# A two-layer gated attention and expert kernel: the first layer's opening reordered, TensorE's waits made finer, the last layer's closing reordered

## Chip, cores and metric

One core of one Trainium2 chip. The metric is device time in microseconds (us) of the slowest core, here the only one, for one execution of the program. The kernel before takes 2208.9 us, the median of 3 runs (2208.14 to 2209.47).

## The reference

The input x is 4 x 1024 tokens of width 512, the context 4 x 64 tokens. Everything is float32. Cut to what matters:

```python
x = x + tanh(g_xattn[0]) * xattn0(layernorm(x), ctx)            # 16 heads of 32, causal mask, 64 keys
x = x + tanh(g_ffn[0])   * experts(layernorm(x))                # shared MLP + one of two experts per token, hidden 2048
x = x + tanh(g_xattn[1]) * xattn1(layernorm(x), ctx)            # 16 heads of 32, biases, no mask
x = x + tanh(g_ffn[1])   * last(layernorm(x))                   # (y - mean(y)) * rsqrt(var(y) + 1e-5) * ln_g + ln_b
```

For these shapes the last term comes out as a normalisation of the normalised x: with m and v the mean and variance of a row of x, its scale is rsqrt(v + eps) times rsqrt(v / (v + eps) + eps), followed by gain and bias rows.

## The kernel before

**Stages.** One program runs attention layer 0, the expert layers (function `mlp`) and attention layer 1 (`final` is true for it), each on the five engines TensorE (PE), VectorE (DVE), ScalarE (ACT), GpSimd (POOL) and SyncE (SP, which issues the loads and stores). Both layers are the function `attention`. The tokens are 8 tiles (NT) of 512, each of 4 groups of 128 (SUB, the index i). Exact products are made from a high and a low half of each operand: `product3` (L115 to L117) issues three matmuls for one product. So each tile that TensorE makes in a PSUM bank is copied twice: ScalarE writes the high half (`hi_half`, L583 to L586), then VectorE the low half (`lo_half`, L723, L729), which counts up the semaphore `free` and so gives the bank back.

**Order.** It is written out by hand in lists of "uses" of a bank. A use's number k sets its bank; a use waits until the use four before it is free. `OPENING` lists the uses before the first step. In layer 0 they are XT_0 (x tile 0 transposed, 4), KEY (4), QT (queries, 4), XT (x tile 1 transposed, 4), VALUE (2). XT_0 goes to the two pair banks (`PAIRS_4`), in which later the scores are made; all others, keys among them, take the four single banks in turn. After this TensorE makes the scores of the four groups (`scores`, L891 and following), VectorE subtracts the row maximum (`softmax_shift`, L706, L708), ScalarE takes the exponential (L569), VectorE sums and takes the reciprocal (`softmax_sum`, L713, L717), and GpSimd multiplies (`normalise`, L428). `FULL_STEP` lists a step for one tile: QT (queries of the next tile), TURN (8 transpositions of the probabilities, L993), PV (4 products with the values), XT (x of the tile after the next, transposed), OUT (4 output products, one for each group). Scores of the next tile are made between these (`PRODUCED`), and tables give the places at which VectorE and ScalarE do the softmax of the next tile (`SCORES`, `EXPONENT`, `SUM`) and the statistics and normalisation of x (`STATS`, `NORM`). An entry whose use isn't in the step's list moves to the next use that is (`placed`, L234). The last but one step of layer 1 has no XT (`NO_XT_STEP`, `PENULT`); the last step of each layer also has no QT (`LAST_STEP`).

**Waits of TensorE that matter.** PV a waits for both low halves of the transpositions 2a and 2a + 1 before its first matmul; the first OUT waits for the low half of PV 3, and so for all four PV. The first query in the opening has one wait before each of its four parts, and, as every use of QT, one for `free` at k - 3, which is 5 for it: the first key's low half.

**Last normalisation (layer 1).** After each OUT, VectorE adds the product to the residual `res` (`residual`, L760), takes statistics (`last_stats`, L768) and, once per tile, mean and variance (`last_mean`, L774). GpSimd makes scale and shift in nine small operations (`last_norm_scale`, L451 to L459), ScalarE applies them (`last_norm`, L576) in the next step, at the places in `LAST_NORM`; entries at QT 3 and PV 0 land, in the last step, before the copy of TURN 2 and of PV 0. GpSimd multiplies by the gain row, adds the bias row (`last_norm_affine`, L467, four groups at once) and adds into the residual (L498), and SP stores the tile. For the very last tile VectorE does the last three operations, group by group (`last_output`, L781, L783, L785), and SP stores each group.

**Loads.** SP issues its queue in order. In layer 0 x tile 2 is loaded in step 0, after a wait for the stores of the keys and values (`kv_stored`), since keys and values lie where later `heads_t` is written. `load_k` copies keys into block-diagonal pairs, after `free` has reached the last key.

## Time and profile before

| what | value |
|---|---|
| profiled execution | 2208.77 us |
| its span (first to last instruction) | 2207.1 us |
| mean granted TensorE clock | 0.99 |
| median of 3 runs | 2208.9 us |
| busy in the span: TensorE, weight loads | 2139.8, 1790.6 us |
| busy: VectorE, ScalarE, GpSimd | 1008.1, 902.9, 908.1 us |

The same by stage, in us of the span (busy time of each engine, and the granted clock, where 1.00 is 2.4 GHz and 0.50 is 1.2 GHz):

| stretch | stage | length | TensorE | VectorE | ScalarE | GpSimd | clock |
|---|---|---|---|---|---|---|---|
| 0 to 68 | layer 0, opening | 68 | 53.4 | 44.6 | 31.7 | 20.4 | 0.95 |
| 68 to 332 | layer 0, steps | 264 | 262.9 | 228.1 | 125.1 | 70.0 | 0.99 |
| 332 to 362 | layer 0, last step | 30 | 26.9 | 14.5 | 11.6 | 10.0 | 1.00 |
| 362 to 1838 | expert layers | 1476 | 1470.3 | 415.5 | 563.4 | 570.8 | 1.00 |
| 1838 to 1893 | layer 1, opening | 55 | 41.9 | 40.8 | 24.6 | 13.3 | 0.94 |
| 1893 to 2144 | layer 1, steps | 251 | 250.3 | 228.6 | 132.3 | 185.0 | 0.99 |
| 2144 to 2207 | layer 1, the end | 63 | 34.2 | 36.0 | 14.2 | 38.5 | 0.85 |

How to read it: matmuls are pipelined and their ends are modelled, so "busy" says that matmuls were under way. A stage in which TensorE is busy all the time is bound by it, and only there does its length in matmuls set the time. In the others one looks for what TensorE waited for. In the rows further down, a line of the timeline gives start, duration, engine, line of the kernel, operation, output and inputs, how many were merged into the row (x4), and in brackets the idle time of that engine just before, and who ended it.

### The profile page before, as it was taken

To read this page: it belongs to the slowest core of one execution; us is meant where nothing else is said; L and a number is where in the kernel's file an instruction comes from. 1 tells how busy PE (TensorE), PEld (TensorE's weight loads), DVE (VectorE), ACT (ScalarE), POOL (GpSimd) and SP (SyncE) were. 2 spreads that over 40 slices of the span, in tenths; PEclk is the share of its full clock that TensorE was granted. 3 is DMA by queue.
4 is the path that set the end of the run, shared out by engine and by line. 5 is a ranking of instruction groups with operands and counts; after the bars stand their busy time and mean duration, and the time that the engine had idled before them with its cause. 6 is when DMAs were issued, how large, how long until landed. Compare 5 with 4: busy or idle time off the path is not lost. (4 is left out here: it accounts for less than half of the span.)

```text
span 2207.1 us, 28964 instructions
## 1 busy us (share of the span) xinstructions
PE 2139.8 (97%) x10334; PEld 1790.6 (81%) x10334; DVE 1008.1 (46%) x1688; ACT 902.9 (41%) x1346; POOL 908.1 (41%) x797
## 2 busy tenths in 40 slices
PE   7999999999999999999999999999999997999994
PEld 6888887888888888887788888888888886788883
DVE  5888885323233233331222222312222126999985
ACT  4454443423222222232444444444444454455552
POOL 2312233400000000006566575675665761478785
PEclk9999999999999999999999999999999999999998
DMA  6223234222020120213444343443443446022312
GB/s 213 79 63 118 69 129 143 68 77 77 0 76 19 57 76 0 76 57 68 139 134 149 104 158 105 147 154 104 145 142 102 154 145 232 25 63 87 100 50 70
DMA packets 113220, 219.01 MB, mean 99 GB/s; under 512 B 36584, under 2 KB 37625, under 8 KB 112892
## 3 DMA queue, kind: packets, MB, share of 16 engines
q1 hardware_dynamic: 103964, 191.30, 27.5%
q0 software_dynamic: 9184, 26.76, 3.5%
q8 instruction: 44, 0.72, 0.1%
q14 instruction: 28, 0.23, 0.0%
HBM read 177.10 MB, written 39.88 MB: 98 GB/s over the span
## 5 line engine op out<-in xcount | busy, mean ns | idle before, releaser
L1235 DVE TENSOR_TENSOR ml_h<-pair,ml_h 128x512 fp32r<-128x512 f32 (+1 forms) x272 | 183.7, 676 | 965.4 <-ACT pair L1384 965.1
L1384 ACT ACTIVATE ml_h<-pair,ml_b 128x512 fp32r<-128x512 f32 (+1 forms) x272 | 184.1, 677 | 861.6 <-PE pair L117 861.6
L115 PE MATMUL bank<-ml_w,ml_h 128*128 128x512 f32 x1056 | 415.1, 393 | 5.7 <-DVE ml_h L1235 5.6
L117 PE MATMUL pair<-xt,ml_w 128*128 128x512 f32 (+1 forms) x1088 | 416.5, 383 | 0.0
L116 PE MATMUL pair<-xt,ml_w 128*128 128x512 f32 (+1 forms) x1088 | 416.5, 383 | 0.0
L115 PE MATMUL pair<-xt,ml_w 128*128 128x512 f32 (+1 forms) x1088 | 416.4, 383 | 0.0
L116 PE MATMUL bank<-ml_w,ml_h 128*128 128x512 f32 x1056 | 411.9, 390 | 0.0
L117 PE MATMUL bank<-ml_w,ml_h 128*128 128x512 f32 x1056 | 411.6, 390 | 0.0
L1227 POOL TENSOR_TENSOR ml_w<-ml_stage,ml_w 128x1024 fp32r<-128x1024 f32 x160 | 384.5, 2403 | 0.0
L116 PEld LDWEIGHTS pair<-xt,ml_w 128*128 128x128 f32 x1088 | 204.4, 188 | 40.7
L115 PEld LDWEIGHTS pair<-xt,ml_w 128*128 128x128 f32 x1088 | 204.4, 188 | 40.5
L115 PEld LDWEIGHTS bank<-ml_w,ml_h 128*128 128x128 f32 x1056 | 198.7, 188 | 47.1 <-DVE ml_h L1235 6.7
L117 PEld LDWEIGHTS pair<-xt,ml_w 128*128 128x128 f32 x1088 | 204.4, 188 | 39.8
L117 PEld LDWEIGHTS bank<-ml_w,ml_h 128*128 128x128 f32 x1056 | 198.7, 188 | 41.7
L116 PEld LDWEIGHTS bank<-ml_w,ml_h 128*128 128x128 f32 x1056 | 198.7, 188 | 39.7
L428 POOL TENSOR_TENSOR a_prob<-a_prob,a_inv 128x1024 f32<-128x1024 f32 x64 | 121.6, 1906 | 240.1 <-DVE a_inv L717 240.1
L1280 POOL TENSOR_TENSOR ml_rstd<-ml_mean_var,eps 128x4 f32<-128x4 f32 x16 | 3.2, 200 | 500.8 <-DVE ml_mean_var L1412 500.8
L1231 ACT ACTIVATE ml_w<-ml_stage 128x1024 fp32r<-128x1024 f32 x160 | 169.7, 1061 | 30.2 <-DMA ml_stage<-w_all 30.2
L1384 ACT ACTIVATE pair<-pair,ml_b 128x512 f32<-128x512 f32 (+1 forms) x272 | 174.3, 641 | 0.0
L1226 POOL TENSOR_TENSOR ml_b<-ml_stage,zero 128x1 f32<-128x1 f32 x160 | 45.4, 284 | 310.7 <-ACT ml_w L1231 310.0
L115 PE MATMUL bank<-xt,a_wq 128*128 128x512 f32 x256 | 103.4, 404 | 5.3 <-issue 4.2
L115 PE MATMUL bank<-a_wo,a_heads_t 128*128 128x512 f32 x256 | 104.2, 407 | 3.6 <-DVE a_heads_t L729 3.6
(183 smaller groups left out, 3332.6 us busy)
## 6 DMA issues: line engine op xcount, KB each, us to landing
ml_stage<-w_all SPq DMA_DIRECT2D x160, 512.5 KB, 3.6
x_tiles<-x SPq DMA_DIRECT2D x22, 1024.0 KB, 6.1
a_res<-x SPq DMA_DIRECT2D x16, 1024.0 KB, 7.9
ml_other<-w_all SPq DMA_DIRECT2D x32, 256.5 KB, 5.9
ml_res<-x SPq DMA_DIRECT2D x8, 1024.0 KB, 5.6
x1s<-ml_res SPq DMA_DIRECT2D x8, 1024.0 KB, 4.3
x<-a_res SPq DMA_DIRECT2D x7, 1024.0 KB, 4.4
out<-a_res SPq DMA_DIRECT2D x7, 1024.0 KB, 4.5
```

Of the source, the lines that this page charges most:

```text
L115: pe.matmul(out, w[0], x[1], start=start, stop=False)
L116: pe.matmul(out, w[0], x[0], start=False, stop=False)
L117: return pe.matmul(out, w[1], x[0], start=False, stop=stop)
L428: pool.tensor_tensor(prob[:, par, i], prob[:, par, i], inv[:, i, :].unsqueeze(2).to_broadcast([P, HEADS, KEYS]), ALU.mult).then_inc(prob_r ...
L1226: pool.tensor_tensor(b1[:, j:j + 1], stage[:, ring, 2 * D:WCOL], zero[:, 0:1], ALU.add)
L1227: pool.tensor_tensor(w_hl[j][:, 1], stage[:, ring, 0:2 * D], w_hl[j][:, 0].bitcast(F32), ALU.subtract).then_inc(w_ready, 1)
L1231: act.activation(w_hl[j][:, 0], stage[:, ring, 0:2 * D], ACT.Copy).then_inc(w_split, 1)
L1235: dve.tensor_tensor(h_hl[:, j % 2, 1, 0:n], hid_bank[j % 2][:, 0:n], h_hl[:, j % 2, 0, 0:n].bitcast(F32), ALU.subtract).then_inc(hid_ready, 1)
L1280: pool.tensor_tensor(rstd[:, :], mean_var[:, :, 1], eps[:, :], ALU.add).then_inc(rstd_done, 1)
L1384: last = act.activation(dst, hid_bank[j % 2][:, 0:n], ACT.Relu, bias=b1[:, j:j + 1])
```

## The change

- Layer 0's opening: keys go to the pair banks and XT_0 to the single banks. VectorE makes the keys' low halves before the statistics of tile 1, and the low halves of the value weights between the queries'; ScalarE copies the first two queries before it normalises tile 1. TensorE makes the scores of groups 0 and 1 before the two values, those of 2 and 3 after them; the softmax on ScalarE and VectorE is interleaved with the values' copies. SP loads x tile 2 once XT_0 is made, ahead of `load_k`; the first step has no such load, and ScalarE waits for `kv_stored` before its first copy to `heads_t`.
- All steps of both layers: PV waits for each of its two transpositions before the part that reads it; the first OUT waits for each PV before the part that reads it.
- Layer 1: scale and shift take five operations, with the scale as (v (1 + eps) + eps^2)^-0.5. `LAST_NORM` moves ahead, to QT 1, QT 2, QT 3 and PV 0; in the last step `LATE_NORM` places it at TURN 5, 6, 7 and PV 2.
- Layer 1's last but one step: VectorE finishes the softmax of the last tile before the first residual.
- Layer 1's last step: the gain for the last but one tile is multiplied by VectorE, group by group (`GAIN`), in place of GpSimd. Statistics follow each residual at once, mean and scale are made in three parts (groups 0 and 1, 2, 3), and the bias row is added to a copy of the residual (`res_b`) ahead of time, so that each last output takes two operations. Two constants are made at the start.

The diff, cut:

```diff
+    F_LINKS = SUB + 1
+    ALL_SCALED = 2 * (NT - 2) + SUB + 1
+    PARTS = [slice(0, 2), slice(2, 3), slice(3, 4)]
+    IN_PAIRS = XT_0 if final else KEY
+    def open_bank(kind, a):
+        return PAIRS_4[a] if kind == IN_PAIRS else bank[(OPENING.index((kind, a)) + BANK_0) % 4][:, :]
...
-    LAST_NORM = {(QT, 3): (0,), (PV, 0): (1,), (TURN, 5): (2,), (TURN, 6): (3,)}
+    LAST_NORM = {(QT, 1): (0,), (QT, 2): (1,), (QT, 3): (2,), (PV, 0): (3,)}
+    LATE_NORM = {(TURN, 5): (0,), (TURN, 6): (1,), (TURN, 7): (2,), (PV, 2): (3,)}
+    GAIN = {(TURN, 7): (0,), (PV, 1): (1,), (PV, 2): (2,), (PV, 3): (3,)}
...
             load_weight(wo_raw, wo, w_in[1])
+            sp.wait_ge(full, FIRST_DONE)
+            sp.dma_start(x[:, 0], xv[2]).then_inc(x_loaded[0], 16)
             sp.wait_ge(cleared, 2)
             sp.wait_ge(free, KEYS_DONE)
             load_k(sp, 0)
...
-            if s.has_w:
+            if s.has_w and (final or not (isinstance(s.u, int) and s.u == 0)):
                 sp.wait_ge(full, s.use - 8)
...
+        def last_norm_scale(t, groups, links, before):
+
+            pool.wait_ge(f_chain, links)
...
+            pool.tensor_tensor(f_var[:, groups], f_mv[:, groups, 1], core.one_eps[:, groups],
+                               ALU.mult).then_inc(f_done, 1)
+            pool.wait_ge(f_done, before + 1)
+            pool.tensor_tensor(f_var[:, groups], f_var[:, groups], core.eps_eps[:, groups],
+                               ALU.add).then_inc(f_done, 1)
+            pool.wait_ge(f_done, before + 2)
+            pool.tensor_tensor(f_scale[:, groups], f_var[:, groups], minus_half[:, groups],
+                               ALU.pow).then_inc(f_done, 1)
+            pool.wait_ge(f_done, before + 3)
+            pool.tensor_tensor(f_shift[:, groups], f_mv[:, groups, 0], f_scale[:, groups],
+                               ALU.mult).then_inc(f_done, 1)
+            pool.wait_ge(f_done, before + 4)
+            pool.tensor_tensor(f_shift[:, groups], zero[:, groups], f_shift[:, groups],
+                               ALU.subtract).then_inc(f_ready, 1)
...
-            pool.wait_ge(f_normed, SUB * (t + 1))
-            for r, op in ((1, ALU.mult), (2, ALU.add)):
-                if r == 2:
-                    pool.wait_ge(f_scaled, 2 * t + 1)
-                pool.tensor_tensor(normed[:], normed[:],
-                                   rows[:, r, :].unsqueeze(1).to_broadcast([P, SUB, D]),
-                                   op).then_inc(f_scaled, 1)
+            if isinstance(t, int) and t == NT - 2:
+                done = 2 * t + SUB
+            else:
+                done = 2 * t + 1
+                pool.wait_ge(f_normed, SUB * (t + 1))
+                pool.tensor_tensor(normed[:], normed[:], rows[:, 1, :].unsqueeze(1).to_broadcast([P, SUB, D]),
+                                   ALU.mult).then_inc(f_scaled, 1)
+            pool.wait_ge(f_scaled, done)
+            pool.tensor_tensor(normed[:], normed[:], rows[:, 2, :].unsqueeze(1).to_broadcast([P, SUB, D]),
+                               ALU.add).then_inc(f_scaled, 1)
+            pool.wait_ge(f_scaled, done + 1)
...
-            last_norm_scale(NT - 1)
+            for n, groups in enumerate(PARTS):
+                last_norm_scale(NT - 1, groups, F_LINKS * (NT - 1) + (3, 5, 7)[n], 4 * (NT - 1 + n))
...
+            if isinstance(t, int) and t == NT - 1:
+                act.wait_ge(f_ready, t + max(i, 1))
+            elif i == 0:
                 act.wait_ge(f_ready, t + 1)
-                if not (isinstance(t, int) and t == 0):
-                    act.wait_ge(out_ready, SUB * t)
+            if i == 0 and not (isinstance(t, int) and t == 0):
+                act.wait_ge(out_ready, SUB * t)
             act.activation(normed[:, i], res[:, par, i], ACT.Identity,
                            bias=f_shift[:, i:i + 1], scale=f_scale[:, i:i + 1]).then_inc(f_normed, 1)
...
             for h in range(2):
                 values_hi(act, h)
+            for use in QT_4[:2]:
+                open_hi(*use)
             norm(1, 1)
-            for use in QT_4 + XT_4:
+            for use in QT_4[2:] + XT_4:
                 open_hi(*use)
             act.activation(gate[:, :], core.gate_in[:, :], ACT.Tanh).then_inc(core.gate_done, 1)
-            for use in VALUES_2:
-                open_hi(*use)
             weights_hi(1, wo_hl)
-            for i in range(SUB):
+            for i in range(2):
                 exponent(0, 0, i)
+                open_hi(VALUE, i)
+            for i in range(2, SUB):
+                exponent(0, 0, i)
...
-            exponents, last_norms = placed(EXPONENT, s.plan), placed(LAST_NORM, s.plan)
+            exponents = placed(EXPONENT, s.plan)
+            last_norms = placed(LAST_NORM if s.has_v else LATE_NORM, s.plan)
...
+                if (kind, a) == (PV, 0) and isinstance(s.u, int) and s.u == 0:
+                    act.wait_ge(kv_stored, 48)
                 if kind != OUT:
                     hi_half(kind, a, s.use, k)
...
+        def last_biased(i):
+            dve.wait_ge(free, ALL_USES - SUB + i + 1)
+            dve.tensor_tensor(res_b[:, i], res[:, (NT - 1) % 2, i], rows[:, 2, :], ALU.add).then_inc(f_biased, 1)
+
+        def last_gain(i):
+            dve.wait_ge(f_normed, SUB * (NT - 2) + i + 1)
+            dve.tensor_tensor(normed[:, i], normed[:, i], rows[:, 1, :], ALU.mult).then_inc(f_scaled, 1)
...
-            at, before = normed[:, i], 2 * (NT - 1) + 2 * i
+            at = normed[:, i]
             dve.wait_ge(f_normed, SUB * (NT - 1) + i + 1)
             dve.tensor_tensor(at, at, rows[:, 1, :], ALU.mult).then_inc(f_scaled, 1)
-            dve.wait_ge(f_scaled, before + 1)
-            dve.tensor_tensor(at, at, rows[:, 2, :], ALU.add).then_inc(f_scaled, 1)
-            dve.wait_ge(f_scaled, before + 2)
-            dve.tensor_tensor(res[:, (NT - 1) % 2, i], res[:, (NT - 1) % 2, i], at, ALU.add).then_inc(out_ready, 1)
+            dve.wait_ge(f_biased, i + 1)
+            dve.wait_ge(f_scaled, ALL_SCALED + i + 1)
+            dve.tensor_tensor(res_b[:, i], res_b[:, i], at, ALU.add).then_inc(out_ready, 1)
...
             for use in XT_0_4:
                 open_lo(*use)
-            norm_stats(1, 1, 1)
             dve.wait_ge(small_in, 48)
             for use in KEYS_4:
                 open_lo(*use)
-            for k in range(KC):
+            norm_stats(1, 1, 1)
+            open_lo(QT, 0)
+            for k in range(2):
                 values_lo(dve, k)
-            for use in QT_4 + XT_4:
+            open_lo(QT, 1)
+            for k in range(2, KC):
+                values_lo(dve, k)
+            for use in QT_4[2:] + XT_4:
                 open_lo(*use)
             dve.wait_ge(core.made, 4)
-            for use in VALUES_2:
-                open_lo(*use)
             softmax_shift(0, 0, 0, 0)
-            for i in range(1, SUB):
+            softmax_shift(0, 0, 0, 1)
+            open_lo(VALUE, 0)
+            softmax_sum(0, 0, 0)
+            open_lo(VALUE, 1)
+            for i in range(2, SUB):
                 softmax_shift(0, 0, 0, i)
                 softmax_sum(0, 0, i - 1)
             softmax_sum(0, 0, SUB - 1)
...
+            closing = final and s.has_v and not s.has_w
+            shifts, sums, gains = placed(SCORES, s.plan), placed(SUM, s.plan), placed(GAIN, s.plan)
             for k, (kind, a) in enumerate(s.plan):
-                for i in shifts[kind, a] if s.has_v else ():
+                if closing and (kind, a) == (OUT, 0):
+                    for i in range(2, SUB):
+                        softmax_shift(s.u + 1, v_par, s.pair + s.par, i)
+                        softmax_sum(s.u + 1, v_par, i - 1)
+                    softmax_sum(s.u + 1, v_par, SUB - 1)
+                apart = closing and kind == OUT
+                for i in shifts[kind, a] if s.has_v and not apart else ():
                     softmax_shift(s.u + 1, v_par, s.pair + s.par, i)
...
+                if final and not s.has_v and kind == OUT:
+                    last_stats(s, a)
+                    if a > 0:
+                        last_mean(PARTS[a - 1], F_LINKS * (NT - 1) + 2 * a)
+                    last_biased(a)
+                for i in gains[kind, a] if final and not s.has_v else ():
+                    last_gain(i)
+                if final and s.has_v and kind == OUT and a > 0:
                     last_stats(s, a - 1)
...
@@ -964,12 +1014,14 @@
             pe.wait_ge(normed_x, 2 * SUB)
             for use in XT_4:
                 open_use(*use)
+            pe.wait_ge(free, QUERY_DONE)
+            scores(0, 0, 0, False)
+            scores(0, 0, 1, False)
             pe.wait_ge(v_ready, KC)
             for use in VALUES_2:
                 open_use(*use)
-            pe.wait_ge(free, QUERY_DONE)
-            for i in range(SUB):
-                scores(0, 0, i, i >= 2)
+            scores(0, 0, 2, True)
+            scores(0, 0, 3, True)
...
                 elif kind == PV:
-                    pe.wait_ge(free, s.after((TURN, 2 * a + 1)))
                     for j in range(2):
+                        pe.wait_ge(free, s.after((TURN, 2 * a + j)))
                         mm = product3(pe, bank[k % 4][:, :], [vbd[:, h, a, j] for h in range(2)],
                                       [prob_t[:, (2 * a + j) % 4, h] for h in range(2)], j == 0, j == 1)
...
-                    if a == 0:
-                        pe.wait_ge(free, s.after((PV, 3)))
                     for g in range(KC):
+                        if a == 0:
+                            pe.wait_ge(free, s.after((PV, g)))
                         mm = product3(pe, bank[k % 4][:, :],
                                       [heads_t[:, h, g, a * P:(a + 1) * P] for h in range(2)],
                                       [wo_hl[:, h, g] for h in range(2)], g == 0, g == KC - 1)
...
```

Lines that only pass `open_bank` on, the constants (1 + eps, eps^2), the new semaphores and the nine old operations of `last_norm_scale` are left out.

## Rows read from the trace of the kernel before

**Rows 1.** Busy time by stage: stretch, length, busy us (count), clock, DMA.

```profile
362.00:1838.00 1476.00, 1470.34 (x6674) 1217.53 (x6674) 415.49 (x773) 563.44 (x828) 570.84 (x529) 1.00 0.32 101
...
2144.00:2207.00 63.00, 34.20 (x152) 26.85 (x152) 36.01 (x61) 14.15 (x22) 38.45 (x28) 0.85 0.19 67
```

**Rows 2.** TensorE in order of time, layer 0's opening: start, us, what, idle before.

```profile
24.85 0.76 PE L115 MATMUL bank<-xt,a_wq 128*128 128x512 f32 x1 [4.18 <-issue]
...
38.63 1.48 PE L876 MATMUL bank<-ident,x_tiles 128*128 128x128 f32 x12
...
41.05 0.47 PE L115 MATMUL bank<-a_wv,a_c_hl 128*128 128x512 f32 x1
...
46.57 0.28 PE L115 MATMUL pair<-a_kbd,a_qt 128*128 128x256 f32 x1
...
67.15 1.09 PE L993 MATMUL bank<-ident,a_prob 128*128 128x128 f32 x8 [2.87 <-POOL a_prob L428]
```

**Rows 3.** VectorE in order of time, layer 0's opening.

```profile
21.44 2.46 DVE L688 BATCH_NORM_STATS2 a_stats<-x_tiles 128x6 f32<-128x512 f32 x4
...
24.30 1.63 DVE L741 SCALAR_TENSOR_TENSOR a_k_all<-bank,a_bias_k,a_k_all 128x256 fp32r<-128x256 f32 x4
...
48.21 1.23 DVE L702 TENSOR_TENSOR a_prob<-pair,mask 128x1024 f32<-128x1024 f32 x1
...
64.37 0.25 DVE L717 RECIPROCAL a_inv<-a_mass 128x16 f32<-128x16 f32 x1
```

**Rows 4.** Two stretches with their granted clock (columns as in rows 1).

```profile
25.00:31.00 6.00, 6.00 (x15) 4.69 (x16) 3.33 (x7) 2.30 (x4) 3.51 (x3) 0.52 0.31 52
...
67.00:72.00 5.00, 4.85 (x19) 4.00 (x20) 3.43 (x11) 1.08 (x2) 4.92 (x5) 0.66 0.00 0
```

**Rows 5.** The load of the value weights: KB each, us from issue to landing.

```profile
a_wv_raw<-wv SPq DMA_DIRECT2D x1, 1024.0 KB, 12.4
```

**Rows 6.** TensorE in order of time, waits in layer 0's second and last steps.

```profile
119.71 0.47 PE L115 MATMUL bank<-a_prob_t,a_vbd 128*128 128x512 f32 x1 [0.38 <-DVE a_prob_t L729]
...
347.46 0.47 PE L115 MATMUL bank<-a_prob_t,a_vbd 128*128 128x512 f32 x1 [0.74 <-DVE a_prob_t L729]
...
350.58 0.47 PE L115 MATMUL bank<-a_wo,a_heads_t 128*128 128x512 f32 x1 [1.50 <-DVE a_heads_t L729]
```

**Rows 7.** A middle step of layer 1: GpSimd, ScalarE, TensorE in order of time.

```profile
1968.72 0.20 POOL L451 TENSOR_TENSOR a_f_var<-a_f_mv,eps 128x4 f32<-128x4 f32 x1 [0.55 <-DVE a_f_mv L774]
...
1972.57 0.20 POOL L459 TENSOR_TENSOR a_f_shift<-zero,a_f_shift 128x4 f32<-128x4 f32 x1
...
1969.47 0.69 ACT L583 ACTIVATE a_qt<-bank,a_bias_q 128x512 fp32r<-128x512 f32 x1 [2.03 <-PE bank L117]
...
1972.78 0.48 PE L115 MATMUL bank<-xt,a_wq 128*128 128x512 f32 x1
```

**Rows 8.** The last steps and the tail, each engine in order of time.

```profile
2159.12 0.37 DVE L774 BATCH_NORM_AGGREGATE a_f_mv<-a_f_stats 128x2 f32<-128x6 f32 x4
...
2161.91 0.47 PE L115 MATMUL bank<-a_prob_t,a_vbd 128*128 128x512 f32 x1 [0.79 <-DVE a_prob_t L729]
...
2163.66 0.81 ACT L576 ACTIVATE a_normed<-a_res,a_f_shift,a_f_scale 128x512 f32<-128x512 f32 x1 [2.73 <-POOL a_f_shift L459]
...
2169.09 9.23 POOL L467 TENSOR_TENSOR a_normed<-a_normed,a_rows 128x2048 f32<-128x2048 f32 x2 [0.96 <-ACT a_normed L576]
...
2187.46 0.75 DVE L760 SCALAR_TENSOR_TENSOR a_res<-bank,gate,a_res 128x512 f32<-128x512 f32 x1 [1.37 <-PE bank L117]
...
2194.88 0.69 DVE L781 TENSOR_TENSOR a_normed<-a_normed,a_rows 128x512 f32<-128x512 f32 x1 [5.01 <-ACT a_normed L576]
...
2202.49 0.69 DVE L785 TENSOR_TENSOR a_res<-a_res,a_normed 128x512 f32<-128x512 f32 x1
```

**Rows 9.** Expert layers' start: VectorE, then GpSimd, in order of time.

```profile
372.00 2.90 DVE L1430 CUSTOM_DVE_ANT_0 ml_product<-x_tiles,ml_gate_rows 128x512 f32<-128x512 f32 x1
...
371.96 2.39 POOL L1227 TENSOR_TENSOR ml_w<-ml_stage,ml_w 128x1024 fp32r<-128x1024 f32 x1
```

72 lines of the change are left out of this document (26 added, 46 removed).

## Prediction

> **What bounds the kernel now.** I began with the busy times by stage (the table ahead gives them for all stages; the two that matter most are [rows 1]). TensorE is busy for 97% of the span; the expert layers, 1476 us, have 6 us without it. Loose are the first 68 us, the last step of layer 0 and the last 63 us, where TensorE has 34. The attention steps between are full, so only what shortens a wait of TensorE counts there. Next I read TensorE in order of time for the gaps, each with what ended it, and beside each gap the engine it waited for. Since the expert layers wait for nothing but TensorE's own order, what layer 0 saves should reach the end whole.
>
> **Opening of layer 0.** TensorE stands still for 4.18 us before the first query projection [rows 2]. The profile puts it down to issue; by the code it waits for `free` to reach 5, the first key's low half. VectorE gives that only after the statistics of tile 1, 21.44 to 24.30 [rows 3]. The new order makes the keys' halves first, so the first starts at 21.44 instead of 24.30: TensorE starts 2.86 us earlier, at 21.99, after a gap of 1.32. (Moving keys to the pair banks takes away no wait by itself: the wait for 5 is still written. It costs nothing either: those banks are free until the first scores.)
> The clock comes next. After the 4.18 us gap the granted clock is 0.52, the 1.2 GHz level, from 25 to 31 us [rows 4]. The 48 products of the four queries take 38.63 - 24.85 = 13.78 us; 24 products of the same width, the values, take 46.57 - 41.05 = 5.52, or 0.23 each [rows 2]. At that rate 48 take 11.04, so the low clock costs 2.74. After a third of that gap I take it to stay high. The bounds are 0 and 2.74.
> Third, the values' 5.52 us of TensorE stood before the first scores and now stand after two score groups. VectorE's softmax, which began at 48.21, can begin 2.86 + 2.74 + 5.52 = 11.1 us earlier, at 37.1. From there VectorE is the bound: it works without a break to 64.4, and now does two value halves of about 0.65 us in between. Its last reciprocal comes 11.1 - 1.3 = 9.8 us earlier, at 54.6 [rows 3]. GpSimd's last normalisation follows as now, and the first transposition of the first step, now at 67.15, comes at 57.3. **Term 1: -9.8.**
> What I cost at nothing, and its cover: the statistics of tile 1, now 1.5 us later for GpSimd's shift, end before the second query is copied, and ScalarE's normalisation of tile 1 is wanted only at 33. VectorE's low halves of the value weights, between queries, are wanted at 38. On SP the load of x tile 2 moves from behind the stores to about 17.8, ahead of the pair copies of the keys, which need the queue at 23. Its 1 MB shares the DMA engines with the value weights, which land 12.4 us after their issue at 7.8, about 20.2 [rows 5]. ScalarE takes them at 21.1 for 2.0 us and would then wait until 24.9 for the first query, so a landing up to 2.7 us later stays hidden. The wait of ScalarE on the stores of keys and values (48) stands before its copy of the first heads at about 65; those stores should be done near 55. Behind it are only that step's copies.
>
> **Finer waits of TensorE.** Four products per step get a wait for each half, and the first output product a wait for each of its four heads. In layer 0 the third value product waits 0.38 us for a low half in three of the steps [rows 6]; with the first half there it starts at once and the second half comes within its 0.7 us of work. **Term 2: -1.1.** In layer 0's last step the gaps are 0.79 (of the same kind as the next), 0.74 and 1.50 [rows 6]. The output's nine products for heads 0 to 2 are 2.1 us of work, more than the 1.5 for which head 3 is late. **Term 3: -3.0.** Added waits that are met cost nothing: the first query already has a wait before each of its four parts.
>
> **Steps of layer 1: a small loss.** The last normalisation's scale is now 5 GpSimd operations in place of 9. The nine run from 1968.72 to 1972.77 [rows 7]; without one power of 1.0 us and three small ones of 0.28 the five end at about 1970.85. But ScalarE's first use of them moves ahead of its copy of the second query, which now starts at 1969.47. So this copy waits until 1970.85, then for 0.7 of normalising (0.81 long, but the next operation starts 0.1 before its end): it starts at 1971.6, its low half ends at 1973.0, and the fourth query, which needs the bank's low half and now starts at 1972.78, starts at 1973.1. That is 0.3 us in each of 6 steps. **Term 4: +1.9**, with bounds of 0 and 6 x 0.8.
>
> **The end.** In the last but one step VectorE works from 2144.09 to 2159.5 with 0.9 us of waiting [rows 8]. With the softmax first, its inputs are all there and it ends at 2158.6; residuals come later, the last at 2156.9, and hold the fourth transposition until 2157.0. GpSimd can start 3.6 us earlier, since its normalised tile comes earlier, and ends the last softmax near 2155.4, before: 2159.1. VectorE is what counts. The first value product needs only the first low half, so it starts at 2159.3 instead of 2161.91: -2.6.
> In the last step ScalarE's third copy waited behind a normalisation that waited for GpSimd's scale until 2163.66 [rows 8]. The normalisations now stand later, and the gaps of 1.78, 0.42, 0.71 and 1.50 before the outputs, with a low clock that costs some 1.5 us, shrink to about 1.4 in all. I carried each copy (0.5 to 0.6) and low half (0.6), with the four new gains on VectorE (0.65 each): outputs start at 2167.8, with two later parts 0.3 and 0.6 late, and the last ends 7.7 us earlier than before, its residual at 2179.8 instead of 2187.46.
> Now the tail. GpSimd's 9.23 us of multiply and add [rows 8] is half as long, but waits for the fourth gain at 2171.4; its add and the sum into the residual run to about 2180.7. **Here a row speaks against the change.** While GpSimd runs a 2.39 us tensor operation, a VectorE operation with two inputs in SBUF, 0.69 us alone, takes 2.90 and ends with it [rows 9]. The Trainium skill, SBUF — State Buffer, section "SBUF: two separate sides", has this as an exclusive lock: the loser is blocked for the whole instruction. By this rule the added rows `last_biased`, which are of that kind, would each wait for a long GpSimd sum. By the row too: the first (ready at 2173) ends at 2176.7, the second (2178.4) at about 2182. VectorE's residuals, statistics and third `last_biased` then end at 2186.4. The first output follows; four outputs of two operations take 1.37 each where three took 2.06 (2194.88 to 2203.1 [rows 8]), to 2191.9. Were there no such blocking, the scales in parts (1.7 us each after 2180.7) would set the pace, to 2189.3. I take the row: the last output is 2203.1 - 2191.9 = 11.2 earlier. The 4 us of the last store stay. **Term 5: -11.2**, bounds -13.8 and, should the low clock return in the outputs and not be hidden, -9.
>
> **Sum.** -9.8 - 1.1 - 3.0 + 1.9 - 11.2 = -23.2. The profiled execution took 2208.77 us (span 2207.1, and 1.7 around it), 0.13 under the median of 2208.9. So 2185.6 from the one and 2185.7 from the other; I say 2185.6.
>
> **Rivals.**
> (a) The lock does not bite in the tail: GpSimd's sums pass beside VectorE's added rows. For it: the row shows one kind of operation, a product of the expert layers, and not this one. Against it: both are tensor operations with two inputs in SBUF. Time 2183.0. Chance 0.13.
> (b) The early copy does not stall layer 1, because the low half is just in time: term 4 is 0 and the time 2183.7. Chance 0.12.
> (c) The clock falls in the opening all the same: 2188.3. For it: a gap of 2.87 before 67.15 is followed by a clock of 0.66 [rows 2, 4]; against it: the new gap is less than half of that. Chance 0.15.
> (d) Something in the opening that I called covered is late (weights behind the x load, or the shift behind VectorE's work), and half of term 1 goes: about 2190.5. Chance 0.08.
> (e) The other side: ScalarE's normalisation ahead of the second query's copy blocks much longer than I think, because the scale comes late. Nothing else that the copy feeds can go on: low half, bank, fourth query. To eat the 25 us that the other terms give, each of the six steps must lose 4.2 us or more, so the scale must be ready 3.9 us later than 1970.85, two later even than all nine operations end now. With 5 us a step the time would be 2213.7. Nothing in the rows shows such a delay. Chance 0.02.
> (f) The saved waits return elsewhere, within 0.2% of before (about 4.4 us, about what a measurement of this kernel can tell from no change). Chance 0.03.
> The forecast itself has 0.47.
>
> **How the numbers follow.** The time is the likeliest case's. Downwards (a) and (b) together give 2181; if the clock also stays high after the now 2.4 us gap before the first transpositions, 2179.5. Upwards (c) with part of (d) gives 2191. The range 2179.5 to 2191 leaves out (e), (f), the worse part of (d) and some of each sum. All but (e) and (f) are faster by over 0.2%: 0.95; the same 0.03; slower 0.02.
>
> **What would show it.** In TensorE's order of time: first query near 22.0 at 0.23 us a product, first transposition near 57.3; no gap of 0.38 in layer 0's third value product; outputs of its last step about 14 us earlier than 350.58; in layer 1 a gap of about 0.3 before each fourth query. In the end: the last residual about 7.7 earlier relative to the step before, `last_biased` operations of 2 to 4 us beside GpSimd's sums, outputs 1.4 apart. I am wrong if the first transposition moves by less than 7 us, if the outputs are held by GpSimd's scales and not by VectorE, or if layer 1's steps grow by over 1 us.

## Result, and the profile after

The changed kernel takes 2194.1 us (median of 4 runs, 2189.9 to 2196.8), the kernel before 2208.8; ratio 0.9928, interval 0.9912 to 0.9945. The forecast was 2185.6 with a range of 2179.5 to 2191. So the sign was right, and the gain of 14.7 us was overstated by 8.5. The profiled execution took 2193.96 us, with a span of 2191.8 against 2207.1, 15.3 less. Its order of time shows where the forecast's 23.2 went.

TensorE of the changed kernel, in order of time (start, us, line, operation, gap before it and what ended it):

```profile
21.91 0.47 PE L117 MATMUL bank<-xt,a_wq 128*128 128x512 f32 x1 [1.54 <-issue]
...
57.00 1.72 PE L1045 MATMUL bank<-ident,a_prob 128*128 128x128 f32 x8 [2.32 <-POOL a_prob L442]
...
109.51 0.50 PE L117 MATMUL bank<-a_prob_t,a_vbd 128*128 128x512 f32 x1 [0.29 <-DVE a_prob_t L754]
...
329.15 0.47 PE L117 MATMUL bank<-a_prob_t,a_vbd 128*128 128x512 f32 x1 [0.19 <-DVE a_prob_t L754]
...
1037.96 0.80 PE L117 MATMUL bank<-ml_w,ml_h 128*128 128x512 f32 x1 [3.11 <-DVE ml_h L1287]
...
1822.07 0.79 PE L117 MATMUL bank<-ml_w,ml_h 128*128 128x512 f32 x1 [2.57 <-DVE ml_h L1287]
...
1844.11 3.67 PE L926 MATMUL pair<-ident,x_tiles 128*128 128x128 f32 x16 [6.26 <-ACT x_tiles L583]
1849.49 0.77 PE L117 MATMUL bank<-xt,a_wq 128*128 128x512 f32 x1 [1.71 <-DVE xt L754]
...
2041.76 0.50 PE L117 MATMUL bank<-xt,a_wq 128*128 128x512 f32 x1 [0.34 <-DVE a_qt L748]
```

The first query starts at 21.91 where it was 24.85 [rows 2], the first transposition at 57.00 where it was 67.15. The third value product still waits 0.29, where it was 0.38 [rows 6]. In layer 1 a gap of 0.16 to 0.34 stands before the fourth query, in five steps.

The granted clock in six stretches (the columns are busy us and count of each engine, then PEclk, DMA share and GB/s), first of the kernel before:

```profile
1051.00:1055.00 4.00, 3.91 (x10) 3.09 (x11) 0.80 (x3) 3.92 (x5) 4.00 (x5) 0.57 0.37 125
1853.00:1860.00 7.00, 3.68 (x16) 3.28 (x16) 5.01 (x11) 4.96 (x8) 0.03 (x1) 0.53 0.99 350
```

and of the changed one:

```profile
22.00:33.00 11.00, 11.00 (x49) 9.05 (x50) 8.33 (x19) 5.54 (x8) 1.86 (x4) 1.00 0.79 243
...
1037.00:1044.00 7.00, 6.04 (x15) 4.79 (x16) 1.67 (x8) 3.95 (x5) 6.51 (x8) 0.52 0.47 139
1822.00:1826.00 4.00, 3.94 (x10) 3.14 (x11) 2.77 (x5) 2.26 (x4) 0.00 (x0) 0.57 0.00 0
1844.00:1853.00 9.00, 7.19 (x25) 6.09 (x26) 6.46 (x16) 4.72 (x9) 1.61 (x4) 0.52 1.04 384
```

The queries of layer 0 now run at the full clock (1.00; 0.52 before, [rows 4]). The expert layers have two stalls in which TensorE waits for a half that VectorE makes. Before:

```profile
1051.09 0.59 PE L115 MATMUL bank<-ml_w,ml_h 128*128 128x512 f32 x1 [2.94 <-DVE ml_h L1235]
...
1834.08 0.50 PE L115 MATMUL bank<-ml_w,ml_h 128*128 128x512 f32 x1 [2.70 <-DVE ml_h L1235]
```

After the change they last 3.11 and 2.57 us, much the same. But behind the first the 1.2 GHz level now stays for 6.8 us where it stayed for 3.4, behind the second for 3.4 where there was none, and in layer 1's opening for 10.2 where it stayed for 6.8.

The end: GpSimd's sums and VectorE beside them.

```profile
2164.20 4.62 POOL L486 TENSOR_TENSOR a_normed<-a_normed,a_rows 128x2048 f32<-128x2048 f32 x1 [6.09 <-DVE a_normed L806]
2168.97 4.84 POOL L516 TENSOR_TENSOR a_res<-a_res,a_normed 128x2048 f32<-128x2048 f32 x1
...
2180.99 0.69 POOL L473 TENSOR_TENSOR a_f_shift<-zero,a_f_shift 128x1 f32<-128x1 f32 x1
```

```profile
2166.14 3.23 DVE L802 TENSOR_TENSOR a_res_b<-a_res,a_rows 128x512 f32<-128x512 f32 x1
2169.29 0.74 DVE L783 SCALAR_TENSOR_TENSOR a_res<-bank,gate,a_res 128x512 f32<-128x512 f32 x1
...
2171.02 3.34 DVE L802 TENSOR_TENSOR a_res_b<-a_res,a_rows 128x512 f32<-128x512 f32 x1
...
2175.95 0.66 DVE L802 TENSOR_TENSOR a_res_b<-a_res,a_rows 128x512 f32<-128x512 f32 x1
2176.52 0.74 DVE L783 SCALAR_TENSOR_TENSOR a_res<-bank,gate,a_res 128x512 f32<-128x512 f32 x1
...
2183.74 0.69 DVE L815 TENSOR_TENSOR a_res_b<-a_res_b,a_normed 128x512 f32<-128x512 f32 x1
```

The added rows take 3.23 and 3.34 us beside a sum and 0.66 without one. The last output ends at 2184.4, 18.8 us earlier than before [rows 8]; the span ends only 15.3 earlier. That is the surprise. These are the times at which the closing instructions end, from the trace's own records:

```
                GpSimd's last    its DRAIN    SyncE has the   last operation
                operation ends   ends         stores, drained of the span ends
before          2194.00          2202.43      2205.41         2207.07
changed         2181.69          2190.12      2186.66         2191.81
```

GpSimd's DRAIN at the end of the program ends 8.43 us after its last operation in both. Before, the stores came later and hid it. Now it is the last to arrive, and 3.5 us of the gain stop there. After the last to arrive, some 1.7 us of barriers and clearing follow in either kernel.

In the profiled executions, then, shifts against the kernel before:

| stretch | forecast | profile |
|---|---|---|
| opening of layer 0, to the first transposition | -9.8 | -10.15 |
| layer 0's full steps | -1.1 | -0.2 |
| layer 0's last step | -3.0 | -2.9 |
| expert layers and layer 1's opening | 0 | +3.4 |
| layer 1's full steps | +1.9 | +2.65 |
| end, to the last output | -11.2 | -11.6 |
| from there to the end | 0 | +3.5 |
| sum | -23.2 | -15.3 |

### The profile page after: what moved, and what is told of

Same layout as the page of the kernel before. It is cut to its first block and busy times, and to the rows that moved or that the text cites. A ratio compares the mean times of both kernels' runs of the same rounds, so it can differ in the third digit from the quotient of the medians.

```text
span 2191.8 us, 28957 instructions
## 1 busy us (share of the span) xinstructions
PE 2139.8 (98%) x10334; PEld 1790.7 (82%) x10334; DVE 1013.8 (46%) x1694; ACT 902.5 (41%) x1346; POOL 892.9 (41%) x776
```

## The experiments

Medians in us; the ratio is to runs of the kernel before on the same chip. Single runs of the changed kernel scatter by some 6 us, so steps of under 3 us are read from the profile.

Below, "the closing step" is layer 1's last but one step, "added rows" are the `last_biased` operations, and "fillers" are products whose result nobody reads, put where TensorE would stand still.

**The changed kernel again (r1).**

> The changed kernel again, unedited, for its spread and as the base of the three others of this group. Theory: its runs scatter by some 7 us where the kernel before scatters by 1.3, because in some executions the low clock (granted 0.50) follows the stall at about 1038 us and the one at 1844 for twice or three times as long as in others; so the time is 2190 to 2197 us, and whichever profile is taken shows between 3.4 and 10 us of low clock at these two places. GpSimd's closing wait ends 8.4 us after its last operation, whatever the time. Rival (the scatter lies in a transfer): the low-clock stretches are as in the first profile, and the difference stands in front of another gap.

Measured: 2191.7 (2187.5 to 2193.1), ratio 0.9921 (0.9909 to 0.9933). This time the low clock was in the first queries, was absent behind the expert layers' first stall (behind the second it stood for 3.4 us), and was in layer 1's opening and first step:

```profile
22.00:35.00 13.00, 12.79 (x50) 10.42 (x51) 8.76 (x20) 5.52 (x9) 1.62 (x4) 0.87 0.82 254
57.00:61.00 4.00, 2.10 (x14) 1.88 (x15) 4.00 (x7) 1.40 (x3) 4.00 (x2) 1.00 0.01 5
1037.00:1044.00 7.00, 5.48 (x24) 4.51 (x25) 2.19 (x9) 3.88 (x5) 6.17 (x7) 1.00 0.48 145
1839.00:1846.00 7.00, 2.98 (x15) 2.98 (x16) 4.72 (x6) 4.46 (x8) 0.93 (x2) 0.51 0.96 339
1880.00:1887.00 7.00, 6.23 (x19) 5.27 (x20) 4.23 (x12) 1.20 (x2) 1.92 (x3) 0.51 0.00 0
```

The queries took 12.7 us, not 11.15. The same program meets the low clock at different stalls from run to run, so that is scatter and no property of the change. The drain again ended 8.43 us after GpSimd's last operation.

**GpSimd released earlier (r2).** The last group's scale: VectorE makes the variance and the shift, GpSimd the power.

```diff
-            for n, groups in enumerate(PARTS):
+            for n, groups in enumerate(PARTS[:2]):
                 last_norm_scale(NT - 1, groups, ...)
+            pool.wait_ge(f_own, 1)
+            pool.tensor_tensor(f_scale[:, SUB - 1:], f_var[:, SUB - 1:], minus_half[:, SUB - 1:],
+                               ALU.pow).then_inc(f_done, 1)
```

> The last group's scale: VectorE makes its first two operations and the last two, GpSimd only the power, so GpSimd's last operation ends at about 2179.2 instead of 2181.7; VectorE has 0.5 us more. Theory (the span ends at GpSimd's last operation + 8.44 for its drain + 1.65 for the clearing): the span shrinks by 2.5 us against the changed kernel, to 2189.3, although the last store lands 0.5 later. Rival (the extra 3.5 us between the last store and the end belong to the store or to SyncE): the span grows by 0.5.

Measured: 2190.0, ratio 0.9913 (0.9901 to 0.9926); too close to the changed kernel's to tell by time. In its profile the last residual and the last output come 0.5 and 1.4 us later than in the first profile of the changed kernel, GpSimd's last operation 1.7 earlier, and the span's end 1.7 earlier. The end went with GpSimd (drain 2188.44, SyncE 2188.02) and not with the stores: the theory's side, though 0.8 less than expected, since the power waited for VectorE until 2179.08 and took 0.93.

**ScalarE's norms at their old places (r3).**

```diff
-    LAST_NORM = {(QT, 1): (0,), (QT, 2): (1,), (QT, 3): (2,), (PV, 0): (3,)}
+    LAST_NORM = {(QT, 3): (0,), (PV, 0): (1,), (TURN, 5): (2,), (TURN, 6): (3,)}
```

> The changed kernel, but in layer 1's full steps ScalarE's normalisations of the last norm are back at their old places (fourth query, first value product, sixth and seventh transposition); the closing and the last step keep theirs. Theory (the normalisation ahead of the second query's copy is what holds the fourth query): the gaps of 0.16 to 0.34 before each fourth query vanish and the six steps give back 2.7 us; in the closing step the last normalised group comes some us later for GpSimd, which may delay the sums of GpSimd there but not the residuals of the last tile by more than 1. Time 2.7 us under the changed kernel, and no less than 1.5. Rival (the steps grew because of the waits in parts of TensorE, or of GpSimd's new order): the steps stay 0.4 us longer each, and the time the same.

Measured: 2189.7, ratio 0.9920 (0.9907 to 0.9933), the same time. The five gaps are gone, and from layer 1's first step to the closing step's outputs the kernel gains the 2.8 us. But the closing step gives 1.9 of it back, and more to the clock, which stayed low for 6.8 us behind a longer stall:

```profile
2142.91 3.68 PE L1045 MATMUL bank<-ident,a_prob 128*128 128x128 f32 x16 [2.86 <-POOL a_prob L442]
```

In the changed kernel this gap is 0.99. The early norms free GpSimd early in the closing step; there they are worth having, in the six full steps they are not. So term 4's cause stands, and the two uses have to be split.

**Products into one stall (r4).**

```diff
+                for _ in range(22):
+                    pe.matmul(score_bank[0][:, 0:D], c_hl[:, 0, 0, 0:P], wv_hl[:, 0, 0], start=True, stop=True)
                 pe.wait_ge(normed_x, SUB)
```

> The changed kernel with 22 products of 512 columns more on TensorE (into a pair bank that the first transpositions overwrite), put where it stands still for 6.26 us before layer 1's first transpositions. They are 5.0 us of work at 0.227 each. Theory (the low clock at layer 1's opening is what the stall leaves, and costs about 4 us of the 10.2 us at half speed): the clock stays high from 1838 to the queries, the sixteen transpositions take some 1.9 us instead of 3.67, the four queries start 1.5 us earlier and take 11.0 us instead of about 12.6; time 3 us under the changed kernel. Rival (VectorE's low halves set the pace of the transpositions and queries, so the clock is hidden): under 1 us. Worse: if the products delay the transpositions, up to 1 us over.

Measured: 2190.9, ratio 0.9920 (0.9907 to 0.9933). Under the unedited kernel beside it by 0.8 us: the rival was right.

```profile
1840.44 1.97 PE L926 MATMUL pair<-ident,x_tiles 128*128 128x128 f32 x16 [1.54 <-ACT x_tiles L583]
...
1845.97 0.64 PE L117 MATMUL bank<-xt,a_wq 128*128 128x512 f32 x1 [3.56 <-DVE xt L754]
```

The transpositions got faster, VectorE's halves set the pace, the gap behind them grew from 1.71 to 3.56, and the low clock came there, for 3.4 us. With this one stall filled, it came at the next.

**The parts alone on the kernel before: opening (s1), finer waits (s2), layer 1 (s3).**

> The kernel before with the change's opening of layer 0 alone (keys' banks, order of halves and statistics, load of x tile 2, values between scores, ScalarE's wait on the stores). Theory (this part carries all of term 1 and nothing else): first transpositions end at about 59 instead of 68.6, the shift stays -9.6 to -10 to the end of the expert layers, and the time is 9.8 us under the kernel before, give or take 2 by where the low clock falls. Rival (the low clock in the opening comes back in most executions, so that the gain is nearer 8): whether granted 0.50 follows the gap before the first query, and the four queries take 12.7 us rather than 11.2.

Measured: 2201.0 against 2208.7, ratio 0.9954 (0.9940 to 0.9968). The first transposition comes at 58.90, 8.3 us earlier; queries 12.76 us, 3.4 of them at the low clock. In nine profiles with this opening and no fillers in it the clock stayed high in three (from the end of the first transpositions to the first step's: 39.5 to 40.0 us) and fell in six (41.4 to 41.6); the kernel before took 49.3. Rival (c) is the commoner case.

> The kernel before with TensorE's finer waits alone (a wait for each half in the value products, for each head in the first output product). Terms 2 and 3 of the prediction together: 4.1 us in layer 0, and more in the last step. Theory from the changed kernel's trace: in the full steps the gap of 0.38 only moves behind the first half and shrinks to 0.29, so term 2 is 0.2 to 0.3; the last step of layer 0 gives 2.9; the last step of layer 1 gives up to 1.5 more, as its gap of 1.5 before the first output goes too. Time 4 to 5 us under the kernel before. Rival (part of this is the opening's doing): under 2.

Measured: 2202.1, ratio 0.9965 (0.9952 to 0.9979), more than expected. In its profile (of the longest of the five runs, 2205.5): layer 0's full steps give 0.2 from the waits, layer 0's last step 3.0, layer 1 with its end 3.4. The finer waits carry more than the prediction's two terms, because a part of term 5 is theirs.

> The kernel before with layer 1's part alone (scale in five operations, norms at their new places, softmax of the closing step first, gains and added rows on VectorE, scale in parts). Theory: the first layer and the experts are as before; layer 1's full steps grow by 2.7 us in all (the gap before each fourth query); the end runs from the last step's first transposition as in the changed kernel but for the 1 to 1.5 us of the output's finer wait; GpSimd's drain of 8.44 us ends the span. Time: 2.7 - 7.7 - 1.0 (tail: outputs 1.4 apart from 2178.8 on would give -3.5 more, the drain takes it back to about 0) = 6 to 7 us under the kernel before, span end 10.1 us after GpSimd's last operation. Rival (no bound by the drain): 10 us under.

Measured: 2207.8 against 2208.7 (11 runs), ratio 0.9993 (0.9984 to 1.0002): nearly nothing. Expected was 6 to 7, so this was a miss. In its profile the steps lose 2.75 and layer 1's opening, whose order the edit leaves as it was, 3.6, with the clock low there for 13.7 us; the last output is 2.1 earlier all the same (2201.05 for 2203.19), 9.0 better than the 6.9 late with which the closing step began; then the drain holds the span to its end 10.1 us after GpSimd's last operation (2198.31 to 2208.43), though SyncE was done at 2203.27. The expectation had missed the opening's clock, and had counted as this part's own what the finer waits bring (3.4 above). Alone, layer 1's part is hardly worth its edits.

**Three repairs together (c1).** Old places in full steps, new ones in the closing step; the four added rows behind the last statistics; GpSimd's last part reduced to the power.

```diff
-            last_norms = placed(LAST_NORM if s.has_v else LATE_NORM, s.plan)
+            last_norms = placed(LAST_NORM if s.has_w else EARLY_NORM if s.has_v else LATE_NORM, s.plan)
...
-                    last_biased(a)
+                    for i in range(SUB) if a == SUB - 1 else ():
+                        ...
+                        last_biased(i)
```

> The changed kernel with three edits: ScalarE's last norm at its old places in the six full steps of layer 1 and at the new ones in the closing step; VectorE's four added-row operations after the last statistics instead of between them; the last group's scale split so that GpSimd has only the power. Theory: 2.7 us back in the steps with no stall in the closing step (first run with the old places everywhere: 2.86 before its first transposition, here 1.0); no added-row operation of over 1 us, for GpSimd's long sums have ended by then, so outputs start 2 us earlier; GpSimd's last operation comes about 4 us earlier and the span ends 10.1 us after it or 5.2 us after the last output, whichever is later. Together about 6 us under the changed kernel, 2185 or less. Rival (VectorE's added rows are merely moved, so that outputs start no earlier): 3 us under it.

Measured: 2187.5 (2186.7 to 2189.1), ratio 0.9899 (0.9884 to 0.9914), some 5 us under the changed kernel, where 2185 or less was expected. The closing step's gap stayed at 0.98, the full steps have none, and the last residual comes 5.3 us earlier. From the start of the last step's outputs to the span's end it takes 28.0 us, the changed kernel 31.0. VectorE's added rows beside no sum:

```profile
2173.11 1.89 DVE L808 TENSOR_TENSOR a_res_b<-a_res,a_rows 128x512 f32<-128x512 f32 x3
2177.01 0.16 DVE L819 SCALAR_TENSOR_TENSOR a_f_shift<-a_f_mv,a_f_scale 128x1 f32<-128x1 f32 x1 [2.02 <-POOL a_f_scale L530]
```

Three in 1.89 us: the lock is what had stretched them. The second row shows a new wait of 2.02 for GpSimd's power.

**Another order of the end (c2).** VectorE makes all of scale and shift but the power, and the first outputs before the last added rows.

> The run c1 with another order of the last 15 us: GpSimd makes only the power of each of the three parts, VectorE the rest (one operation of 0.15 before it, one after); VectorE makes the outputs of the first groups before the added rows of the last two, where in c1 it stood still for 2.0 us for GpSimd's last power. Theory (the end is the later of GpSimd's last operation + 10.1 and the last output + 3.9): GpSimd ends about 2 us after its sum instead of 4.9, the last output about 1.9 us earlier against the last residual; span 1.5 to 2 us under c1's 2187.3, with SyncE and not GpSimd's drain as the last to arrive. Rival (ScalarE's four normalisations and the semaphores between three engines take the gain): within 0.5 of c1.

Measured: 2186.5 (2182.8 to 2190.3), ratio 0.9900 (0.9884 to 0.9915); again, unedited, beside w2:

> The run c2 once more, unedited, beside w2 on the same chip: median 2186 with a scatter of 5 to 7 us, the low clock at other places than in its first profile (there none in layer 0 and 13.7 us in layer 1's opening).

2187.0, ratio 0.9898 (0.9881 to 0.9914). By time not to be told from c1. The profiled spans are 2.5 us shorter (2184.8, 2184.7), but that isn't the edit's doing: they lead by 3.3 and 3.4 at the start of the last step's outputs already, with 17.1 and 20.5 us of low clock up to there where c1 has 27.3. From there to the span's end c1 takes 28.0 us and c2 28.8, both times, so the new order lost 0.8. SyncE is now the last to arrive, 1.2 us behind the drain. What held it was unforeseen:

```profile
2164.31 4.38 DVE L809 TENSOR_SCALAR a_f_var<-a_f_mv 128x2 f32<-128x2 f32 x1
2168.60 0.74 DVE L786 SCALAR_TENSOR_TENSOR a_res<-bank,gate,a_res 128x512 f32<-128x512 f32 x1
```

An operation over two elements, with one input, took 4.38 us beside GpSimd's last sum (2164.09 to 2168.67), and the third residual waited for it.

**Products into all stalls of the openings (w1, w2).**

> The run c2 with products more on TensorE in the places where it stands still: 6 before layer 0's first query, 9 before the first transpositions of each layer's first step, 22 before layer 1's first transpositions and 12 before its first query, each 0.23 us and shorter together than the gap they fill. Theory (the low clock follows gaps of 1.5 us and more; where no such gap is left there is none, and each stretch of granted 0.50 that falls on the products costs about half its length): no stretch at 0.50 between 9 us and the expert layers, none between 1838 and 1890 (in the other profiles 3.4 to 20 us there in all); queries of layer 0 take 11.2 us instead of 12.8, those of layer 1 11.1 instead of 12.7; time 3 to 5 us under c2, and a smaller spread. Rival (as in the run with 22 products in one place, the low clock only moves to the next gap, or VectorE sets the pace anyway): within 1 us of c2. Worse: products that outlast their gap, up to 1 us each.

Measured: 2189.2, ratio 0.9909 (0.9895 to 0.9922), where 3 to 5 us under c2 were expected; it is not to be told from c2, and not faster. Two of the fillers stood behind the wait that ends the gap, and only delayed the queries (in layer 0 the first comes 5.96 us after the transpositions before it, in c2 4.86; in layer 1 the 12 products ran from 1848.71 to 1853.25 in front of them). With these two right behind the transpositions:

```diff
-                pe.wait_ge(free, QUERY_DONE - KC - 3)
+                pe.wait_ge(free, VALUES_DONE)
                 warm(12, open_bank(QT, 0), ...)
...
-            pe.wait_ge(free, FIRST_DONE)
-            warm(6, open_bank(QT, 0), ...)
+            pe.wait_ge(free, 1)
+            warm(5, open_bank(QT, 0), ...)
```

> w1 with its two misplaced fillers mended: they waited for the same halves as the query itself, so they came after the gap and not in it. Now 5 products fill the gap before layer 0's first query and 12 that before layer 1's, both right behind the transpositions; the 22 and the two 9s stay. Theory (the low clock comes only behind gaps, and costs 1.6 us a stretch of 3.4 where products run): layer 0's opening, from the end of the first transpositions to the first step's, takes 39.5 us (39.5 without and 41.5 with a low stretch so far); layer 1's, from the first value product to the end of the first step's fourth query, 54 to 55 us (55.5 to 59.4 so far); together 2 to 4 us under the mean of the same kernel without fillers, and a smaller spread. The stall of some 3 us in the expert layers at about 1035 us stays, so 1 to 2.5 us of scatter stay there. Rival (the low clock does not follow the gaps here): the two openings as in the kernel without fillers, times within 1 us of it.

Measured: 2182.9 (2182.5 to 2184.6), ratio 0.9876 (0.9859 to 0.9892), 4.1 us under c2 in the same group. Clock 1.00 in both openings:

```profile
22.00:34.00 12.00, 11.28 (x50) 9.03 (x49) 9.76 (x22) 6.49 (x9) 1.86 (x4) 1.00 0.73 214
...
1842.00:1861.00 19.00, 17.42 (x90) 14.41 (x91) 9.75 (x21) 9.04 (x16) 1.61 (x4) 1.00 0.89 313
1880.00:1884.00 4.00, 3.30 (x19) 2.88 (x20) 3.21 (x6) 1.09 (x2) 0.65 (x1) 1.00 0.02 4
```

Layer 1's opening took 54.05 us, layer 0's 39.97. With the gaps filled there is no low clock in either opening, and c2 in the same group is slower in each of its runs. That the scatter goes too isn't shown: this group's runs spread over 2.1 us with fillers and 2.3 without, and over all groups the runs of one kernel with the new opening spread over 2.3 to 7.5 us without fillers and over 1.4 to 5.4 with them.

**The same products in the changed kernel (f1) and in the one before (f0).**

> The changed kernel with w2's fillers (5, 9, 22, 12 and 9 products in the gaps of the two openings), nothing else. Theory (the low clock behind these gaps costs the changed kernel what it cost c2): 3 to 4.5 us under the changed kernel, 2188 to 2190, no stretch of granted 0.50 in either opening, and a scatter of 2 to 3 us instead of 7. Rival (w2's gain came of c2's edits, or of chance): under 1.5 us.

Measured: 2187.8 (2185.0 to 2188.9), ratio 0.9899 (0.9884 to 0.9914), 4 to 6 us under the changed kernel.

> The kernel before with fillers in the same gaps, as long as its own are: 13 products before layer 0's first query (into a pair bank), 10 before the first transpositions of either layer, 26 and 4 in layer 1's opening. Theory (the kernel before loses to the low clock too: 2.7 us in layer 0's queries, 1 at each first transposition): 3 to 5 us under it, so that the clock's share in the change's gain is 1 us or less either way, and the forecast's clock term of 2.74 shows as the queries' 13.95 us shrinking to 11.2. Rival (the low clock costs the kernel before less than the changed one): under 2 us.

Measured: 2202.5 (2200.8 to 2204.0), ratio 0.9969 (0.9957 to 0.9981), 5.9 under the kernel before; more than expected. Queries 11.18 us instead of 13.95, the first transposition at 64.74. Both kernels lose about as much to the clock, so it doesn't explain why the change gives less than the forecast's other terms; and between these two, with the clock high in both openings, the change can be read without it. By time it gives 14.7 us (2202.5 to 2187.8), as much as without fillers. By profile:

| f1 against f0, profile | shift |
|---|---|
| first transposition (64.74, 57.82) | -6.9 |
| end of layer 0's outputs (357.76, 347.65) | -10.1 |
| fourth query of layer 1's first step ends (1893.93, 1883.84) | -10.1 |
| closing step's outputs start (2139.34, 2131.23) | -8.1 |
| last step's outputs start (2169.95, 2155.60) | -14.35 |
| last output ends (2196.86, 2179.26) | -17.6 |
| span ends (2200.76, 2186.64) | -14.1 |

**What GpSimd's sums hold (c3, c4).** Two forms of c2's small operation: moved behind the last statistics (c3), or left beside the sum as another instruction (c4); both with w2's fillers.

```diff
-            dve.tensor_scalar(f_var[:, PARTS[n]], f_mv[:, PARTS[n], 1], 1 + EPS, EPS * EPS, ALU.mult, ALU.add)
+            dve.scalar_tensor_tensor(out=f_var[:, PARTS[n]], in0=f_mv[:, PARTS[n], 1], scalar=1 + EPS,
+                                     in1=core.eps_eps[:, PARTS[n]], op0=ALU.mult, op1=ALU.add)
```

> w2 (c2's edits and the fillers) with the first two of VectorE's TENSOR_SCALAR operations moved from beside GpSimd's sum to behind the last statistics. Theory (GpSimd's sum holds this operation until it ends, and so the third and fourth residual): the third residual starts 2.7 us behind the second instead of 6.2, the last one 3.3 us earlier less what TensorE's outputs allow, 2.6; no VectorE operation of over 1 us there; time 2.5 us under w2, 2180.3, the end set by SyncE or GpSimd's drain within 1 us of each other. Rival (the operation waited for something else than the sum): it takes as long at its new place and the time stays.

Measured: 2179.7 (2178.6 to 2180.1), ratio 0.9863 (0.9846 to 0.9879): the fastest of all, 29 us under the kernel before and 12 to 14 under the changed one.

```profile
2158.41 0.75 DVE L786 SCALAR_TENSOR_TENSOR a_res<-bank,gate,a_res 128x512 f32<-128x512 f32 x1 [1.09 <-PE bank L119]
2159.20 0.69 DVE L794 BATCH_NORM_STATS2 a_f_stats<-a_res 128x6 f32<-128x512 f32 x1
...
2161.13 0.75 DVE L786 SCALAR_TENSOR_TENSOR a_res<-bank,gate,a_res 128x512 f32<-128x512 f32 x1 [0.90 <-PE bank L119]
...
2165.25 0.21 DVE L809 TENSOR_SCALAR a_f_var<-a_f_mv 128x2 f32<-128x2 f32 x2
```

Residuals 2.72 apart, each waiting for TensorE; two TENSOR_SCALARs in 0.21. From the last step's outputs to the end it takes 26.5 us, where w2 takes 28.8: 2.3 us are the edit's, the rest of the 3.2 between the medians isn't.

> w2 with the three TENSOR_SCALAR operations replaced by SCALAR_TENSOR_TENSOR with the added constant as a tensor, at the same places. 
Measured: 2183.6 (2182.4 to 2184.8), ratio 0.9880 (0.9864 to 0.9897); 28.9 us from the last step's outputs to the end, as w2. Theory B:

```profile
2162.52 4.38 DVE L809 SCALAR_TENSOR_TENSOR a_f_var<-a_f_mv,eps_eps 128x2 f32<-128x2 f32 x1
2166.82 0.74 DVE L786 SCALAR_TENSOR_TENSOR a_res<-bank,gate,a_res 128x512 f32<-128x512 f32 x1
```

This run also says something on the clock. Its 22 products did not last as long as the wait in layer 1's opening: 2.26 us of it stayed open, and behind them the clock was low for 3.4 us:

```profile
1842.10 1.22 PE L952 MATMUL pair<-ident,x_tiles 128*128 128x128 f32 x6 [2.26 <-ACT x_tiles L586]
```

## Why the prediction was wrong

The steps that failed are the last sentence of term 5, which left out GpSimd's drain (3.5 us), and the clock, of which term 1 counted 2.74 us as sure; term 2 overlooked a wait, and term 4 was mis-sized.

**Term 1 (-9.8)** was right in the profiled execution (-10.15), by the luck that its clock stayed high: it counted 2.74 us for the clock as sure. In six of nine profiles the clock fell for 3.4 us and the queries took 12.7 us, of which 1.6 are its cost; so mostly 1.2 us are gained of the 2.74. Rival (c) was given 0.15 and happens two times in three. "After a third of that gap I take it to stay high" is the step that failed. (The gap is 1.5 to 2.0 us, not 1.32, and one of 2.0 was followed by the low clock in c1 and by none in c2.) With the clock out of it the term is -7.2 (f0 and f1, from the first transpositions' end to the first step's), which is the gap and the values' 5.5 less the 1.3 of the value halves.

**Term 2 (-1.1)** was 0.2. The wait of 0.38 was put down to TensorE's wait for both halves, with the first half there. But the third value product takes the bank that transposition 5 had, and a use waits until the use four before it is free. So it waits for the low half of transposition 5, the second of its two, whatever the finer wait says: in a full step both waits are for the same count of `free`, the step's first use + 11. The trace agrees. VectorE makes that half from 118.88 to 119.57 before and from 108.77 to 109.45 after, and the product starts 0.14 and 0.06 us behind it; only this difference was to be had.

```profile
118.88 0.68 DVE L729 TENSOR_TENSOR a_prob_t<-bank,a_prob_t 128x512 fp32r<-128x512 f32 x1
...
108.77 0.68 DVE L754 TENSOR_TENSOR a_prob_t<-bank,a_prob_t 128x512 fp32r<-128x512 f32 x1
```

**Term 3 (-3.0)**, the finer waits of layer 0's last step, was right (-2.9; and in s2 alone 3.0).

**Term 4 (+1.9)** had the right mechanism and place, and was mis-sized: 2.65. The rows show the norm ahead of the copy (gap 0.34 at 2041.76), and with the query's slower start such a step loses 0.3 to 0.6, not 0.3; the old places gave back 2.8. It is the norm's place that costs, not the five operations.

**Term 5 (-11.2)** reached its last output to 0.4 us, with added rows of 3.2 and 3.3 where 2 to 4 was said, and outputs 1.40 apart where 1.37 was. Rival (a) falls: added rows beside a sum 3.2 us, without one 0.68 (c1). What failed is its last sentence, "the 4 us of the last store stay". Of them 2.2 are the store's and 1.7 the clearing's, and they stay; but GpSimd's drain now ends behind the store. Its 8.43 us were in the trace of before too, from 2194.00 to 2202.43, with 3 us to spare. The forecast moved the stores by more than those 3 us against GpSimd's last operation, and did not ask which of the two would be last.

**"The expert layers wait for nothing but TensorE's own order"** was a wrong reading. TensorE stands still there for 2.94 and 2.70 us, both times until VectorE has made a half; these are nearly all of the 6 us without it. The stalls are as long after the change, but the clock behind them is scatter. In the profiled execution it took 1.2 us behind the first and 1.2 behind the second, and layer 1's opening the rest of the +3.4. This is not owed to the change: between f0 and f1 the shift is -10.1 at layer 0's end and still -10.1 behind layer 1's opening. The stretch from layer 0's last output to layer 1's values took 1478.6 to 1485.3 us in the profiles of all kernels, whose code hardly differs there.

So, of the 8.5 us that are missing: the drain 3.5, terms 2 and 4 together 1.65, and the clock the rest, somewhat over 3. In the profiled execution that is the +3.4 just named. Over all runs it is, by its size, the 2.74 that term 1 counted as sure: with the clock high in both openings of both kernels the change gives 14.7 us, as much as without fillers, so on balance it gains nothing from the clock. What sets how long the low clock stays behind one and the same stall isn't settled. The runs show that it changes from run to run, that it was absent from the openings where the gaps were filled or nearly so (w2, c3, f1 and f0, with up to 1.85 us left open), and that it was there where 2.26 us stayed open (c4). Gaps aren't all of it: in r3 3.4 us of low clock began at 1025.9 although TensorE hadn't stood still; the eight products just before were slow ones, 4.1 us in all for what takes 0.23 each elsewhere.

## To carry to other kernels

Ask which engine arrives last at the closing barrier, not which instruction does: GpSimd wants its last operation 8.4 us before the end, so give its last small steps to another engine or put them first. On VectorE, put TENSOR_TENSOR, TENSOR_SCALAR and SCALAR_TENSOR_TENSOR that read only SBUF, however small, where no long GpSimd operation runs. Where TensorE must stand still, as here for 1.5 to 7 us, products into a free bank are worth trying, in all gaps of the stretch and in front of the wait; here they gave 4 to 6 us. And before a finer wait is given a price, look at what else the same use waits for.
